# Attention values projected with tokens on partitions and moved by DMAs inside the chip; half layers of the router take four banks in turn

## Chip, core and metric

One core of one Trainium2 chip runs the whole kernel. The metric is the device time of one execution in microseconds (us): the median of the runs shown. PE is the matmul engine (TensorE), PEld its weight loads, DVE the vector engine, ACT the scalar engine, POOL GpSimd, SP the sync engine, which issues most DMAs. PSUM has eight banks of 512 fp32 columns; the kernel calls them `bank[0]` to `bank[7]`, the first four also `low`, the last two `high`.

## What is computed

One layer of a vision transformer in fp32: 64 images of 36 patches (2304 tokens), width 256, 16 heads of 16, 8 experts of hidden width 512 of which each token takes two, and one shared layer.

```python
h = silu(patches @ W1 + b1) @ W2 + b2                   # tokens, 768 -> 256 -> 256
n = layernorm(h)
q, k, v = (n @ w.T + b for w, b in (q, k, v))           # 16 heads of 16
h = h + softmax(mask(q @ k.T / 4)) @ v @ o_w.T + o_b    # causal, within an image
n = layernorm(h)
logits = gelu(n @ gw1 + gb1) @ gw2 + gb2                # router, exact gelu
gates = the two largest of softmax(logits), else 0
out = h + mlp(n, Ws1, Ws2) + sum_e gates[:, e] * mlp(n, We1[e], We2[e])
```

## The kernel before

All engines' programs are written out by hand, and semaphores order them. There are four stages.

**Attention with the embedding** runs in 22 steps, one for each group of 3 images (108 tokens; the last group has one image). `step_a(s)` is written once for each engine, `step_late(s)` for PE from step 15 (`LATE`) on. On PE step s holds `scores(s)`, then `probs_t(s - 1)` (transposes of the softmax), then `values(s - 1)`, then projections of keys and queries for a pair of groups (odd steps) or of values (even steps), then the output projection of a finished tile of 128 tokens (`project`). Between them stand parts of the embedding of the next 256 tokens (`embed_part`, table `EMBED_AT`), the second token layer (`token`), the transposes of the two layer norms (`norm1_t`, `norm2_t`) and, in late steps, the router's first layer for finished tokens (`hidden_ahead`). In between, the softmax of group s goes round the other engines: DVE adds the mask and takes the maximum, POOL subtracts, ACT takes exp, DVE sums, POOL multiplies.

**The values** take this way before: `own_values(p)` projects them for a pair of groups with channels on partitions, ACT (`act_values`) adds the bias `vbc` and writes each image twice side by side into `v_t`, PE (`values_two`) transposes every image and half of the channels into banks 0 to 3, and DVE (`dve_values`) multiplies by `half`, so that `v_two` holds, per image, 36 key rows for even heads and 36 for odd heads, the other head's columns zero. `values(g)` then multiplies the softmax with it. The bias lies in one row (`v_row`) and is turned to a column by four tiny matmuls at the start. `v_two` has two buffers, by the group's parity.

**Router.** 9 chunks of 256 tokens. For the first three (`AHEAD`) the hidden layer is made in late steps, half of a chunk (256 of 512 hidden channels) at a time in bank 4, and kept raw by ACT (`act_raw`); `act_gelu` applies gelu when all are there. For the others `route_hidden(j, half)` fills two banks, banks 2 and 3 or 0 and 1 in turn, and ACT applies gelu out of PSUM. `route_logits`, `logits_t` and `rank` follow two, three and four chunks behind; DVE picks two experts (`choose`) and computes the rows of a table in HBM (`slots`), and POOL scatters the tokens there, four indirect DMAs a chunk. Counting up all experts (`totals_done`) lets SP write padding rows behind each expert's tokens. The shared layer's chunks (`shared_hidden`, `shared_out`) fill PE meanwhile.

**Experts.** 43 tiles of 128 rows are loaded by SP, transposed (`rows_t`), multiplied (`up`, `down`) and scattered back; then the outputs are combined and the last shared chunks are made.

SP's queue is in order. In attention it holds the patches of chunk j (`load_patch`, three buffers, each waits until the chunk three before is embedded), then the weights of the later stages, `we1` (4 MB) last; `we2` (4 MB) follows when all `values` are done.

## Time and profile before

| what | us |
|---|---|
| three runs | 500.24, 501.91, 501.6 (median 501.6) |
| the profiled execution, its own time | 500.74 |
| its span in the profile | 498.9 |
| PE busy | 483.6 (97%), weight loads 425.0 (85%) |
| DVE, ACT, POOL busy | 258.3 (52%), 198.6 (40%), 207.0 (41%) |

The profile is of one execution. Its span is the time between the first and the last instruction of the core; 1.8 us lie around it. Busy shares are means over all stages. Matmuls are pipelined and their ends are modelled: a group of PE that shows 0.82 us may be followed after 0.65. True lengths are read from start to start. The profile counts two matmuls for one of the program, except for transposes, which count once.

### The profile page before, as it was taken

What the parts mean: (1) busy time and instruction counts of PE and PEld (TensorE: products, weight loads), DVE (VectorE), ACT (ScalarE), POOL (GpSimd) and SP (SyncE); (2) the same over time, 40 slices, a digit from 0 to 9 for tenths busy, and PEclk for the clock granted to TensorE, in tenths of its full rate; (3) what the DMA queues carried; (4) which work ended last, traced back from release to release, by engine and by line L of the source; (5) the groups of instructions that cost most, each with busy time, mean ns of one, the idle gap of its engine ahead of it and who ended that gap; (6) DMA issues with size and microseconds to landing.
All of it is one profiled execution on the core that took longest, in us unless ns stands there. A gap on an engine that the chain in (4) does not pass through costs nothing.

```text
span 498.9 us, 13880 instructions
## 1 busy us (share of the span) xinstructions
PE 483.6 (97%) x4735; PEld 425.0 (85%) x4736; DVE 258.3 (52%) x695; ACT 198.6 (40%) x509; POOL 207.0 (41%) x273
## 2 busy tenths in 40 slices
PE   7999999999999999998899988999999999999997
PEld 4887888888888888887677878999999999999886
DVE  1546775776667677666445681333333333333293
ACT  1133444354335445446644432343343343343221
POOL 1223565656466546545277750322322322322100
PEclk9999999999999999999999999999999999999999
DMA  8932002490000000000843342222222222221493
GB/s 260 278 87 66 1 10 59 123 407 5 1 1 3 1 3 3 2 3 1 340 191 110 110 167 63 64 79 73 64 73 76 64 81 69 64 79 39 131 356 115
DMA packets 36882, 46.45 MB, mean 93 GB/s; under 512 B 11233, under 2 KB 32770, under 8 KB 36450
## 3 DMA queue, kind: packets, MB, share of 16 engines
q1 hardware_dynamic: 31106, 34.37, 21.5%
q0 software_dynamic: 3792, 10.51, 6.1%
q10 hardware_dynamic: 1936, 0.92, 0.7%
q8 instruction: 32, 0.52, 0.5%
q14 instruction: 16, 0.13, 0.1%
HBM read 31.70 MB, written 14.08 MB: 92 GB/s over the span
## 4 chain that ended last, share of the span: by engine, by line
PE 89%; DVE 3%; SPq 2%; DMA 2%; issue 2%; ACT 1%; POOL 0%; DVEq 0%
PE low L960 15%; PE high L971 15%; PE high L613 10%; PE low L718 9%; PE bank L557 6%; PE low L654 6%; PE bank L902 5%; PE high L679 4%; PE low L710 3%; PE bank L587 3%; PE low L668 3%; PE low L696 2%; PE bank L718 2%; PE bank L950 2%; DMA arena<-in_patch 2%
## 5 line engine op out<-in xcount | busy, mean ns | idle before, releaser
L1699 POOL DMA_INDIRECT away<-routed,etok x43 | 48.8, 1134 | 123.0 <-DVE routed L1546 123.0
L960 PEld LDWEIGHTS low<-routed,arena 128*128 128x128 f32 x688 | 83.5, 192 | 2.9 <-issue 0.8
L960 PE MATMUL low<-routed,arena 128*128 128x128 f32 x688 | 83.8, 275 | 0.6 <-ACT routed L1165 0.6
L971 PE MATMUL high<-arena,routed 128*128 x344 | 81.2, 380 | 0.0
L971 PEld LDWEIGHTS high<-arena,routed 128*128 128x128 f32 x344 | 62.1, 190 | 6.7
L1173 ACT ACTIVATE routed<-low,be1c 128x128 f32<-128x128 f32 x172 | 49.0, 368 | 21.1 <-issue 19.3
L1546 DVE TENSOR_TENSOR routed<-high,arena 128x256 f32<-128x256 f32 x43 | 18.3, 425 | 75.2 <-PE high L971 75.2
L613 PE MATMUL high<-x_all,wattn 128*128 128x216 f32 (+1 forms) x264 | 50.9, 343 | 0.0
L1165 ACT COPY routed<-bank 128x256 f32<-128x256 f32 x43 | 16.0, 372 | 77.3 <-PE bank L950 77.3
L613 PEld LDWEIGHTS high<-x_all,wattn 128*128 128x128 f32 x264 | 45.7, 190 | 0.3
L557 PE MATMUL bank<-arena,tokw 128*128 128x256 f32 x168 | 42.6, 382 | 0.0
L1533 DVE COPY arena<-we 128x1024 f32 x43 | 29.8, 694 | 24.5 <-issue 23.5
L1016 ACT COPY arena<-high 72x432 f32<-72x432 f32 (+1 forms) x44 | 20.0, 504 | 55.5 <-PE high L679 55.5
L1691 POOL DMA_INDIRECT slots<-routed,slot_u x36 | 35.3, 980 | 13.9 <-issue 10.1
L1628 POOL TENSOR_TENSOR arena<-arena,smax 108x576 f32<-108x576 f32 (+1 forms) x22 | 25.4, 1154 | 36.8 <-DVE smax L1225 36.7
L1082 ACT ACTIVATE arena<-low,cols 128x256 f32<-128x256 f32 x60 | 23.4, 475 | 35.6 <-PE low L718 35.6
L1611 POOL TENSOR_SCALAR rstd<-mv 128x1 f32<-128x1 f32 x36 | 8.1, 225 | 65.4 <-DVE mv L1234 35.0
L718 PE MATMUL low<-x_all,ws 128*128 128x256 f32 x144 | 32.8, 381 | 0.0
L902 PE MATMUL bank<-ws,arena 128*128 128x256 f32 x144 | 32.6, 381 | 0.0
L654 PEld LDWEIGHTS low<-arena 32*108 32x108 f32 (+1 forms) x1024 | 26.1, 168 | 7.3 <-issue 4.7
L557 PEld LDWEIGHTS bank<-arena,tokw 128*128 128x128 f32 x168 | 29.4, 190 | 2.9 <-issue 0.3
L902 PEld LDWEIGHTS bank<-ws,arena 128*128 128x128 f32 x144 | 27.1, 190 | 3.6
(165 smaller groups left out, 783.5 us busy)
## 6 DMA issues: line engine op xcount, KB each, us to landing
routed<-slots SPq DMA_DIRECT2D x43, 132.0 KB, 2.2
we<-in_we SPq DMA_DIRECT2D x1, 4096.0 KB, 16.4
arena<-in_we SPq DMA_DIRECT2D x1, 4096.0 KB, 13.5
we<-away SPq DMA_DIRECT2D x9, 256.0 KB, 5.4
arena<-away SPq DMA_DIRECT2D x9, 256.0 KB, 5.9
out_acc<-resid SPq DMA_DIRECT2D x8, 256.0 KB, 6.4
slots<-pad SPq DMA_DIRECT2D x8, 132.0 KB, 1.8
ws<-in_ws SPq DMA_DIRECT2D x2, 512.0 KB, 6.9
```

Source lines behind the costliest of these rows:

```text
L557: last = mm(embed_bank(j, m)[:, m * CHUNK:(m + 1) * CHUNK], w1[:, k, m * P:(m + 1) * P], patch[j % PATCHES][:, k, :], start=k == 0, stop=k ...
L613: last = mm(bank[b][:, c * WIDE:c * WIDE + n], w[:, k, c * P:(c + 1) * P], x_all[:, k, p * WIDE:p * WIDE + n], start=k == 0, stop=k == CD - 1)
L654: last = mm(low[0:n, b, c * 2 * SEQ:(c + 1) * 2 * SEQ].rearrange("p (s k) -> p s k", s=2), q_pad[quad, c, at:at + n], km[quad, c, :, own * ...
L718: last = mm(banks[m // 2][:, at:at + CHUNK], w[:, k, m * P:(m + 1) * P], x_all[:, k, j * CHUNK:(j + 1) * CHUNK], start=k == 0, stop=k == C ...
L902: last = mm(bank[b][:, i * D:(i + 1) * D], gh[j % 2][:, c, i * P:(i + 1) * P], ws2[:, c, :], start=c == 0, stop=c == CH - 1)
L960: last = mm(bank[2 + G.par][:, c * P:(c + 1) * P], up_w[G.par][:, k, c * P:(c + 1) * P], xe_t[G.par][:, k, :], start=k == 0, stop=k == CD - 1)
L971: last = mm(bank[6 + G.par][:, 0:D], ehid_t[G.par][:, c, :], we2[:, ds(e * (CH * D) + c * D, D)], start=c == 0, stop=c == CH - 1)
L1173: last = nc.scalar.activation(ehid_t[G.par][:, c, :], bank[2 + G.par][:, c * P:(c + 1) * P], ACT.Gelu_apprx_tanh, bias=be1c[:, ds(e * CH + ...
L1533: V.tensor_copy(up_w[G.par].rearrange("p k n -> p (k n)"), we1[:, ds(e * (CD * HID), CD * HID)]).then_inc(S["upw_ready"], 1)
L1628: G_.tensor_tensor(p, p, spread_in(smax[0:n, :], [n, H, SEQ]), ALU.subtract).then_inc(S["diff_done"], 1)
L1691: G_.indirect_dma_start(out=a["slots"], out_offset=bass.IndirectOffsetOnAxis(ap=slot_u[:, 2 * t + k:2 * t + k + 1], axis=0), in_=routed[:, ...
L1699: G_.indirect_dma_start(out=away, out_offset=bass.IndirectOffsetOnAxis(ap=etok[G.r][:, 0:1], axis=0), in_=eout[G.r][:, :], in_offset=None) ...
```

## The change

* **Values.** `tile_values` projects a tile of 128 tokens (two in most even steps, table `VALUES_AT`) with the tokens as the stationary side, so that tokens come out on partitions, 256 columns a tile, in bank 1. DVE (`dve_values`) adds the bias row and writes even heads' columns into one half and odd heads' columns into the other half of `v_rows[t % 4]`, whose other columns POOL zeroed once. SP (`move_values`) then moves 36 rows of each image, or the pieces on both sides of a tile's edge, by two DMAs each from `v_rows` to `v_two`. `values` waits for these DMAs, `scores` for the biased values. `values_two`, `act_values`, `vbc`, `v_row` and `half` go.
* **Queue of SP.** Patch 1 stands ahead of `w2` and the bias row `b2r` (before: behind them and `v_row`); the small constants, which ACT's queue loaded before, follow behind them; `move_values` stands between patches and weights; `we1` is cut in eight.
* **Order in the steps.** Parts of the embedding, `norm1_t` and `values` trade places on PE.
* **Router.** `AHEAD` is 4, seven halves are made raw (`RAW`), and half h of a layer takes `half_bank(h)`, so the four banks go in turn; the shared layer goes on with this. `rank` stands ahead of the logits. On DVE `slots(i - 1)` stands ahead of `choose(i)` (before `slots(i - 2)`). ACT's table for gelu is loaded in the last step.
* **Experts.** `shared_out(3)` writes to bank 6, and the second tile's transposes are issued ahead of the loop.

```diff
-AHEAD = 3
+AHEAD = 4
+RAW = 2 * AHEAD - 1
+def half_bank(h):
+    return (h - RAW) % 4
+VALUES_AT = {1: (2,), 2: (3, 4), 4: (5, 6), 6: (7,), 8: (8, 9), 10: (10, 11), 12: (12,), 14: (13, 14), 16: (15, 16),
+             18: (17,)}
+V_ROWS = 4
+def v_pieces(g):
+    pieces = []
+    for i in range(rows_of(g) // SEQ):
+        at, end = g * NG + i * SEQ, g * NG + (i + 1) * SEQ
+        key = 0
+        while at < end:
+            n = min(end, (at // P + 1) * P) - at
+            pieces.append((i, at // P, at % P, key, n))
+            at, key = at + n, key + n
+    return pieces
...
             for k in range(KP):
                 load(w1[:, k, :], a["w1"][:, k, :], f"first{k}_in")
+            load_patch(1)
             load(w2, a["w2"], "w2_in")
             load(b2r, a["rows"][:, 0:D].broadcast_to([P, D]), "b2_in")
-            load(v_row[:], a["rows"][:, D:2 * D], "vrow_in")
-            load_patch(1)
+            load(const[:, 0:SMALL], a["const"][:, 0:SMALL], "const_in")
...
+            def move_values(g):
+                sp.wait_ge(S["v_ready"], (g * NG + rows_of(g) - 1) // P + 1)
+                wait(sp, S["pv_done"], g - 1)
+                for i, t, row, key, n in v_pieces(g):
+                    for s in range(2):
+                        load(v_two[g % 2][s * SEQ + key:s * SEQ + key + n, i, :, :].rearrange("p c n -> p (c n)"),
+                             v_rows[t % V_ROWS][row:row + n, s, :], f"v{g % 2}_in")
...
+            load_patch(3)
+            load_patch(4)
+            move_values(0)
+            move_values(1)
+            load_patch(5)
+            load_patch(6)
+            move_values(2)
+            move_values(3)
+            load_patch(7)
+            move_values(4)
...
+            for e in range(E):
+                move_values(10 + e)
+                load_we1(e)
+            for g in range(10 + E, GROUPS):
+                move_values(g)
...
+            def tile_values(ts, s):
...
+                pe.wait_ge(S["xnt_ready"], ts[-1] + 1)
+                pe.wait_ge(S["mask_done"], s + 1)
+                for t in ts:
+                    at = t % 2 * D
+                    for k in range(CD):
+                        last = mm(bank[1][:, at:at + D], x_all[:, k, t * P:(t + 1) * P], wv[:, k, :], start=k == 0,
+                                  stop=k == CD - 1)
+                    if t == ts[-1]:
+                        last.then_inc(S["v_done"], 1)
...
             def scores(g):
-                wait(pe, S["vtwo_ready"], g - 1)
+                if g > 0:
+                    pe.wait_ge(S["v_ready"], values_before(g))
...
-            def values_two(g):
...
             def values(g):
-                pe.wait_ge(S["vtwo_ready"], g + 1)
+                pe.wait_ge(S[f"v{g % 2}_in"], 16 * v_moved(g))
...
             def route_small(i):
+                rank(i - 4)
                 route_logits(i - 2)
                 logits_t(i - 3)
-                rank(i - 4)
 
             logits_t(0)
             pe.wait_ge(S["prep_dve"], 2)
-            for i in range(AHEAD + 1, CK):
-                for half in range(2):
-                    route_hidden(i, half)
-                if i == AHEAD + 2:
+            for i in range(AHEAD, CK):
+                route_hidden(i, 1)
+                if i + 1 < CK:
+                    route_hidden(i + 1, 0)
+                else:
+                    shared_hidden(0, 0)
+                if i == AHEAD + 1:
                     norm2_t(TT - 1)
                 route_small(i)
...
+            def dve_values(ts):
+                dve.wait_ge(S["v_done"], (0, *VALUES_AT).index(values_step(ts[0])) + 1)
+                for t in ts:
...
+                    at = t % 2 * D
+                    for s in range(2):
+                        own = slice(s * DH, (s + 1) * DH)
+                        last = V.tensor_tensor(
+                            v_rows[t % V_ROWS][:, s, :].rearrange("p (u n) -> p u n", n=2 * DH)[:, :, own],
+                            bank[1][:, at:at + D].rearrange("p (u n) -> p u n", n=2 * DH)[:, :, own],
+                            vbr.rearrange("p (u n) -> p u n", n=2 * DH)[:, :, own], ALU.add)
+                    last.then_inc(S["v_ready"], 1)
...
-            for i in range(CK + 1):
-                if i >= 2:
-                    slots(i - 2)
-                if i < CK:
-                    choose(i)
+            for i in range(CK):
+                if i >= 1:
+                    slots(i - 1)
+                choose(i)
```

PE in step 7, from its scores (L654) to the scores of step 8. L679 is `probs_t`, L557 an embedding part, L668 `values_two`, L595 `norm1_t`, L696 `values`, L606 `norm2_t`, L613 keys and queries, L587 a token layer.

Before:

```order
L654 MATMUL low<-arena 108x72 x24
L679 MATMUL high<-const,arena 72x108 x8
L557 MATMUL bank<-arena,tokw 128x256 x2
L668 MATMUL low<-const,arena 72x128 x6
L595 MATMUL bank<-const,xn 128x128 x2
L557 MATMUL bank<-arena,tokw 128x256 x2
L696 MATMUL low<-arena,v_two 32x36 x24
L606 MATMUL bank<-const,xn 128x128 x2
L613 MATMUL high<-x_all,wattn 128x216 x8
L587 MATMUL bank<-tokw,silu 128x256 x2
L654 MATMUL low<-arena 108x72 x24
```

Now:

```order
L721 MATMUL low<-arena 108x72 x24
L732 MATMUL high<-const,arena 72x108 x8
L619 MATMUL bank<-arena,tokw 128x256 x2
L657 MATMUL bank<-const,xn 128x128 x2
L619 MATMUL bank<-arena,tokw 128x256 x2
L749 MATMUL low<-arena,v_two 32x36 x24
L668 MATMUL bank<-const,xn 128x128 x2
L675 MATMUL high<-x_all,wattn 128x216 x8
L649 MATMUL bank<-tokw,silu 128x256 x2
L721 MATMUL low<-arena 108x72 x24
```

The six transposes of values are gone from between the embedding part and `norm1_t` (now L657); the rest keeps its order.

PE in step 16, a late step with no token layer behind it, from its transposes of the softmax to the scores of step 17. L718 (now L768) is the router's hidden layer, L710 (now L761) the output projection, L699 `tile_values`.

Before:

```order
L679 MATMUL high<-const,arena 72x108 x8
L718 MATMUL bank<-x_all,gw 128x256 x2
L668 MATMUL low<-const,arena 72x128 x6
L710 MATMUL low<-wattn,x_all 128x256 x2
L595 MATMUL bank<-const,xn 128x128 x2
L718 MATMUL bank<-x_all,gw 128x256 x2
L696 MATMUL low<-arena,v_two 32x36 x24
L606 MATMUL bank<-const,xn 128x128 x2
L613 MATMUL high<-x_all,wattn 128x216 x4
L654 MATMUL low<-arena 108x72 x24
```

Now:

```order
L732 MATMUL high<-const,arena 72x108 x8
L768 MATMUL bank<-x_all,gw 128x256 x2
L761 MATMUL low<-wattn,x_all 128x256 x2
L768 MATMUL bank<-x_all,gw 128x256 x2
L749 MATMUL low<-arena,v_two 32x36 x24
L657 MATMUL bank<-const,xn 128x128 x2
L668 MATMUL bank<-const,xn 128x128 x2
L699 MATMUL low<-wattn,x_all 128x256 x4
L721 MATMUL low<-arena 108x72 x24
```

`norm1_t` moved behind `values`, and two tiles of values stand directly ahead of the next scores.

DVE in the router, behind the first `choose`. L1256 (now L1317) is the last layer norm, L1388 (now L1449) begins `choose(1)`, L1408 to L1416 (now L1469 to L1477) are `slots(0)`.

Before:

```order
L1256 TENSOR_SCALAR xn<-resid,mv,rstd 128x256
L1388 TENSOR_REDUCE tokw<-high 128x16
L1390 MAX tokw<-tokw 128x8 x2
L1393 MAX_INDEX whose<-tokw 128x8 x2
L1395 CAST tokw<-whose 128x4
L1397 TENSOR_TENSOR tokw<-const,tokw 128x32
L1398 TENSOR_TENSOR tokw<-tokw 128x16
L1399 TENSOR_TENSOR run<-run,tokw 128x8
L1400 TENSOR_TENSOR run<-run,tokw 128x8
L1408 TENSOR_TENSOR place<-high,const 128x16
```

Now:

```order
L1317 TENSOR_SCALAR xn<-resid,mv,rstd 128x256
L1469 TENSOR_TENSOR place<-high,const 128x16
L1471 SCALAR_TENSOR_TENSOR routed<-tokw,home 128x2x8
L1474 TENSOR_TENSOR hot_place<-tokw,place 128x32
L1476 TENSOR_REDUCE slot_f<-hot_place 128x4
L1477 CAST slot_u<-slot_f 128x4
L1449 TENSOR_REDUCE tokw<-high 128x16
```

The slots of the first chunk moved from behind the second `choose` to ahead of it.

## Rows read from the trace of the kernel before

**Rows 1.** Windows: length, then busy us (instructions) of PE, PEld, DVE, ACT, POOL, PEclk, DMA, GB/s.

```profile
0.00:13.30 13.30, 9.54 (x28) 5.81 (x29) 2.41 (x6) 2.13 (x4) 2.03 (x8) 1.00 0.90 266
...
13.30:241.45 228.15, 222.05 (x3106) 191.41 (x3107) 147.64 (x325) 99.59 (x216) 119.02 (x182) 1.00 0.19 61
241.45:300.30 58.85, 56.58 (x324) 45.82 (x323) 36.40 (x194) 25.55 (x60) 37.16 (x40) 1.00 0.47 179
```

**Rows 2.** Groups by line: busy us, mean ns of one, idle before.

```profile
L668 PE MATMUL low<-const,arena 128*72 128x128 f32 x128 | 17.4, 273 | 0.0
L829 PE MATMUL low<-const,v_row 1*128 1x1 f32 x4 | 0.6, 250 | 0.0
...
L1230 DVE TENSOR_TENSOR tok<-bank,rows 128x256 f32<-128x256 f32 x17 | 7.0, 414 | 5.0 <-PE bank L587 4.7
```

**Rows 3.** Timeline of step 7: start us, busy us, engine, line, operation.

```profile
97.53 1.37 PE L654 MATMUL low<-arena 32*108 32x72 f32 x48
...
99.88 0.41 DVE L1239 TENSOR_SCALAR xn<-tok,mv,rstd 128x256 f32<-128x256 f32 x1
...
100.49 0.82 PE L668 MATMUL low<-const,arena 128*72 128x128 f32 x6
...
101.14 0.38 PE L595 MATMUL bank<-const,xn 128*128 128x128 f32 x2
...
101.36 1.03 PE L557 MATMUL bank<-arena,tokw 128*128 128x256 f32 x4
...
102.42 0.64 PE L696 MATMUL low<-arena,v_two 72*32 72x36 f32 x48
...
103.31 0.44 PE L606 MATMUL bank<-const,xn 128*128 128x128 f32 x2 [0.25 <-DVE xn L1256]
...
107.55 1.37 PE L654 MATMUL low<-arena 32*108 32x72 f32 x48
```

**Rows 4.** Chain of waits in step 7: start us, us, what.

```profile
103.75 2.92 PE high L613 x16
106.67 0.86 PE bank L587 x4
```

**Rows 5.** Waits: us in total, times, longest us.

```profile
PEld low L696 <- DVE v_two L1286: 7.0, 14, 1.2
```

**Rows 6.** Timeline of SP's queue: weights of the start, patch 7, pads.

```profile
0.70 3.33 SPq L461 DMA_DIRECT2D tokw<-in_w  x7
...
72.85 1.24 SPq L461 DMA_DIRECT2D arena<-in_patch  x2
...
286.42 9.46 SPq L498 DMA_DIRECT2D slots<-pad  x8
```

**Rows 7.** DMA issues: KB each, us from issue to landing.

```profile
slots<-pad SPq DMA_DIRECT2D x8, 132.0 KB, 1.8
...
slots<-idle_pad SPq DMA_DIRECT2D x1, 132.0 KB, 15.7
```

**Rows 8.** Timeline of PE at the start.

```profile
13.34 2.86 PE L557 MATMUL high<-arena,tokw 128*128 128x256 f32 x12 [2.23 <-DMA arena<-in_patch]
```

**Rows 9.** Timeline of PE at the end of attention.

```profile
239.94 0.62 PE L759 MATMUL bank<-arena,gw 128*8 128x256 f32 x8 [1.56 <-ACT arena L1065]
...
241.45 0.38 PE L870 MATMUL high<-const,pre 128*128 128x128 f32 x2
```

**Rows 10.** Timeline of the router: first places, first and last scatter, PE's end, first tile.

```profile
248.11 0.17 DVE L1408 TENSOR_TENSOR place<-high,const 128x16 f32<-128x16 f32 x1
...
249.32 1.21 POOL L1691 DMA_INDIRECT slots<-routed,slot_u  x1 [3.21 <-DVE slot_u L1416]
...
294.31 0.96 POOL L1691 DMA_INDIRECT slots<-routed,slot_u  x1 [0.30 <-issue]
294.41 3.62 PE L718 MATMUL low<-x_all,ws 128*128 128x256 f32 x16
...
300.31 0.41 PE L950 MATMUL bank<-const,routed 128*128 128x128 f32 x2 [2.28 <-DMA routed<-slots]
```

More of the change, by code:

```diff
@@ L711, in project, with quarter, hidden @@
                 last.then_inc(S["o_done"], 1)
[L713 to L720 removed]
+            def quarter(j, w, m, b):
+                at = m % 2 * CHUNK
+                for k in range(CD):
+                    last = mm(b[:, at:at + CHUNK], w[:, k, m * P:(m + 1) * P], x_all[:, k, j * CHUNK:(j + 1) * CHUNK],
+                              start=k == 0, stop=k == CD - 1)
+                return last
+            def hidden(j, w, half, b):
+                quarter(j, w, 2 * half, b)
+                return quarter(j, w, 2 * half + 1, b)
             def hidden_ahead(h, part):
@@ L730, in hidden_ahead @@
                     wait(pe, S["raw_ready"], h)
-                m = h % 2 * 2 + part
-                last = hidden(j, gw1, (bank[4], bank[4]), range(m, m + 1))
+                last = quarter(j, gw1, h % 2 * 2 + part, bank[4])
                 if part == 1:
@@ L825, in _ @@
             token(1)
-            pe.wait_ge(S["vrow_in"], 16)
-            pe.wait_ge(S["const_in"], 16)
-            for c in range(CD):
-                last = mm(bank[1][:, c:c + 1], v_row[0:1, c * P:(c + 1) * P], ident[0:1, 0:1], start=True, stop=True)
-            last.then_inc(S["prep_pe"], 1)
             embed(1, 1)
@@ L847, in _ @@
             last_step = GROUPS - 1
+            for part in range(2):
+                hidden_ahead(RAW - 1, part)
             scores(last_step)
             probs_t(last_step - 1)
-            values_two(last_step - 1)
-            values_two(last_step)
+            route_hidden(AHEAD - 1, 1)
             values(last_step - 1)
@@ L934, in _ @@
             for i in range(1, EARLY - 1):
+                for half in range(2):
+                    shared_hidden(i + 1, half)
                 shared_out(i)
-                shared_hidden(i + 2)
+            for half in range(2):
+                shared_hidden(EARLY, half)
             def expert_of(G):
@@ L992, in _ @@
                 if i + 1 < CK:
-                    shared_hidden(i + 1)
+                    for half in range(2):
+                        shared_hidden(i + 1, half)
                 shared_out(i)
@@ L1077, in act_logits @@
                     S["logit_out"], 1)
-            def gelu(out, function, bias, first):
-                for m in range(CH):
-                    at = m % 2 * CHUNK
-                    last = nc.scalar.activation(out[:, m, :], bank[first + m // 2][:, at:at + CHUNK], function,
-                                                bias=bias[:, m:m + 1])
-                return last
-            def act_keys_or_values(s):
-                if s % 2 == 0:
-                    act_values(s // 2)
-                elif s // 2 + 1 < PAIRS:
-                    act_keys(s // 2 + 1)
             def step_a(s):
@@ L1125, in _ @@
             act_keys(0)
-            act_values(0)
             act_exp(0)
@@ L1150, in act_shared @@
                 wait(act, S["so_done"], j - 1)
-                gelu(gh[j % 2], ACT.Gelu_apprx_tanh, bs1c, shared_bank(j)).then_inc(S["shgelu_done"], 1)
+                for m in range(CH):
+                    at = m % 2 * CHUNK
+                    last = nc.scalar.activation(gh[1 - j % 2][:, m, :],
+                                                bank[half_bank(2 * (CK + j) + m // 2)][:, at:at + CHUNK],
+                                                ACT.Gelu_apprx_tanh, bias=bs1c[:, m:m + 1])
+                last.then_inc(S["shgelu_done"], 1)
             act_logits(CK - 2)
```

271 lines of the change are left out of this document (130 added, 141 removed).

## The prediction

> **What bounds the kernel now.** I read the windows first [rows 1]. The reader is to see one bound: PE is busy 222.05 of 228.15 us while tokens are embedded and attended and 56.58 of 58.85 us in the router and the shared layers, with DVE, ACT and POOL far below, and with a granted clock of 1.00, the 2.4 GHz level. The experts behind it are as full. So work taken from PE is worth its whole length unless a wait takes its place, and work taken from ACT or DVE is worth nothing by itself. Next the groups by line [rows 2]: 128 transposes of values and four tiny ones of their bias stand on PE. One step of attention [rows 3] then gives the true lengths, from start to start, since the busy times overlap. The six transposes of step 7 take PE from 100.49 to 101.14, that is 0.65 us, 0.108 each. Matmuls of 216 and 256 columns come from the chain of waits [rows 4]: 2.92/16 = 0.183 and 0.86/4 = 0.215 us. Step 7 lasts 107.55 - 97.53 = 10.0 us.
>
> **The change, part by part.** All sums are against the profiled execution, 500.74 us, which holds a span of 498.9.
>
> *Transposes.* 128 x 0.108 = 13.9 us leave PE. PE has next to no idle time in this stage that could have hidden them, so all of it counts.
>
> *Projection.* Before, 11 pairs x 8 matmuls: 80 x 0.183 + 8 of 144 columns (0.122 in proportion) = 15.6 us. Now 18 tiles x 4 of 256 columns: 72 x 0.215 = 15.5. Nothing gained or lost. ACT's copies of the values go; they were off PE's path. POOL's zeroing of four buffers comes while it is nearly idle, 2.0 us in the first 13.3 [rows 1].
>
> *Waits for `v_two`.* PE's weight loads sat 7.0 us behind DVE in 14 steps [rows 5], but a load runs ahead of its matmul. In step 7 the matmul before ends at 101.36 + 4 x 0.215 = 102.22 and `values` starts at 102.42, so 0.2 is lost. I take 13 x 0.17 and 0.8 for the last group, 3.0 us. Bounds: 0 and 7.0. The wait that takes its place is for a DMA, below.
>
> *Waits for the second norm.* DVE's two multiplications stood ahead of it, between the transposes' end (101.14) and `values` (102.42); without them `xn2` comes about a microsecond earlier. The 0.25 us that step 7 shows at 103.31 [rows 3] stands in four steps: 1.0 us.
>
> *The moves.* 160 DMAs, 8 to a group (6 in some), of up to 36 rows of 1 KB, go through SP's queue, in order with patches and weights. No such move is in the trace of before. Issue: seven weight loads in 3.33 us, 0.48 each; two patch pieces in 1.24; eight pads, each with a register load, in 9.46, 1.18 each [rows 6]. I take 0.45 to 0.5, since nothing is loaded to a register here: 4 us a group in a step of 8 to 10 us. Landing: 1.8 us is the nearest row, and 15.7 the farthest, behind 5 MB of expert weights [rows 7]. I take 2 to 3. A group's buffer is free once `values` of two groups before is done, and it is needed two steps later, so 4 + 3 us stand against some 16. The tightest is group 4: its moves stand behind patch 7, which waits for the embedding of step 4, and are needed 8.1 us later (4.2 rest of that step, 3.9 of the next), against 1.24 + 3.8 + 2.2 = 7.2. So nothing, with up to 1.5 us at the other end. What is queued behind a late move: the next patch and `we1`, which has slack of steps.
>
> *New waits for DVE.* `scores` of the next step now waits for the biased values, since tile values lie in one of its banks. An addition on half of 256 columns lies between half of 0.41 and 0.41 us [rows 2]; I take 0.31, four for two tiles 1.24, plus 0.1 to 0.2 to get going. Behind tile values stand a projection and a token matmul (0.86 each) in most steps. Step 16 has neither: 1.4 us lost; step 18, one tile, 0.7; step 14, only a token ahead, 0.6; steps 2, 4, 8 and 10, where the residual stands behind the four additions on DVE and also gates `scores`, 0.2 each, 0.8. The transposes of `xn` lose 0.65 us of cover: in step 7 `xn` ended at 99.88 + 0.41 = 100.29 [rows 3], and with the six transposes gone PE asks for it at 100.49. That is 0.2 of slack; I take 1.0 us for the steps where it is less. Sum of the new waits: 4.5 us; bounds 0, and 3.5 plus the 11.7 of the first rival.
>
> *Start.* PE waits 2.23 us at 13.34 for patch 1 [rows 8]. It is now issued ahead of 384 KB, 1.4 us at the 266 GB/s of the start [rows 1]. The tiny transposes of the value bias go too, 0.6 [rows 2]. `w2` lands later but before the embedding ends. Both together 2.0 us; bounds 0.6 and 2.8.
>
> *End of attention.* PE waits 1.56 us at 239.94 for the second gelu [rows 9]. The last projection (0.86) now stands ahead of it. The softmax of the last group and gelu stay in series, so I count 0.7.
>
> *Router.* Let T be the first transpose of logits, 241.45 [rows 9]. POOL's first scatter starts at 249.32, T + 7.9, the 36th at 294.31, without a pause, 45.0 later; PE's own work ends at 294.41 + 3.46 = T + 56.4, and it then waits 2.28 us for the first tile, until T + 58.9 [rows 10]. Now `slots(0)` no longer stands behind `choose(1)`, and `rank(0)` stands ahead of the small work: PE reaches it after eight matmul pairs, T + 3.8, DVE starts the places at T + 4.2, and from there to a scatter took 249.32 - 248.11 = 1.2: T + 5.4, that is 2.5 us earlier. The totals come one shared layer (3.46) earlier, so the pads, which ended last before (286.42 + 9.46 = 295.9, [rows 6]), no longer do. That is worth another 0.5. PE has one half layer (1.73) less behind T and one more ahead of it. The first tile is then ready at T + 55.9, and PE at T + 54.7. Gain: 3.0 - 1.7 = 1.3 us. What is late next is POOL's scatters: of what PE still saves behind T nothing comes through.
>
> *Experts and end.* The same instructions; the early second `rows_t` hides in a stage that PE fills. Nothing.
>
> **Sum:** 13.9 + 3.0 + 1.0 + 2.0 + 0.7 + 1.3 - 4.5 = 17.4 us, so 483.3 for an execution like the profiled one. The median of the runs shown, 501.6, stands 0.9 above it, with 1.7 between the runs; I add 0.4 of it: **483.7 us**.
>
> **The rivals.**
>
> *First, the transposes were cover.* They fill PE while `xn` of the token norm is made, ahead of `norm1_t` in 18 steps. If DVE and POOL deliver it no earlier, each step waits the 0.65 us that it saved: 11.7 us, of which I counted 1.0, so 494.4. Half of it gives 489. For it: `xn` hangs on token, statistics, POOL and DVE in series, all started by PE's token matmul, whose distance shrinks, and the residual delays DVE in even steps. Against it: 0.2 us of slack in step 7, and values, which used to stand behind the wait, can't help.
>
> *Second, the halves pay nothing.* If ACT, which makes the gelus one after another, or DVE holds the first scatter at T + 7.9, the 3.0 us behind T are gone: 486.7. Against it: the row of DVE shows `choose(1)` ahead of `slots(0)` as the only reason for two of them.
>
> *Third, on the other side: the moves pace the stage.* Eight moves a group follow one another. Issued and landing one by one at the 1.8 us of a pad [rows 7] they take 14.4 us where a step takes 8.7: 20 steps x 5.7 = 114 us more, 598. It decides from 1.2 us per move on, where 20 x (9.6 - 8.7) eats the 17.4, and the eight pads came 1.18 apart. Against it: those carry a register load each, and the weight loads came 0.48 apart with many in flight. The Trainium skill, DMA: Bandwidth & Descriptors, speaks against this change: each DMA has a fixed part of about 2.0 us whatever its size (Anatomy of one DMA), and transfers under 64 KB are dominated by descriptors (Bandwidth). Charged one by one, 2.0 us would make 16 us a group and some 630 us by an estimate from that page; if it overlaps, as the rows of back-to-back loads show, the sum stands.
>
> **How the numbers follow.** The forecast 0.60, the first rival 0.20, the second 0.14, the third 0.06. Without the new waits it would be 479.2; with most of the first rival 492.5. The range is 479.0 to 492.5; it leaves out the third rival, the worst of the first and a little at the lower end. A measurement of this kernel can tell 0.3% (1.5 us) from no change. Slower takes the third rival, most of it: 0.05; within 0.3% would need it partly: 0.02; faster 0.93.
>
> **What would show it.** In the changed profile: no transposes of values; steps 7 and 8 near 8.9 and 8.3 us; gaps of about 1.4 us ahead of `scores` of step 17 and 0.7 of step 19; no wait of `values` for a DMA; SP issuing moves 0.5 us apart; embedding of patch 1 near 11.5; the first scatter 5.4 us behind the first transpose of logits, and a wait for the first tile of about 1.2 us. Waits of PE for `xn` in most steps would show the first rival, a first scatter at T + 7 or later the second, and waits of `values` for DMAs the third. I am wrong if the attention stage keeps more than half of the 14 us.

## The result, and the profile after

The changed kernel takes 487.64 us, the median of four runs (489.34, 485.96, 488.96, 486.33), beside 501.71 of the kernel before on the same chip: a ratio of 0.9726, interval 0.9679 to 0.9772. The forecast was 483.7 in a range of 479.0 to 492.5. Its direction and its main mechanism held; the gain is 14.1 us where 17 to 18 were expected. The runs lie at two levels, 486 and 489, and the granted clock tells them apart: their spans are 483.7 and 484.1 at a mean clock of 1.000, and 486.1 and 486.7 at 0.996. The profiled execution (489.34, span 486.1) is one of the slower two; of the 2.4 to 2.6 us between the spans, its profile shows 1.7 as work at half clock, and the rest stays open.

Windows up to T (now 231.48), and from there to the first tile; columns as in [rows 1].

```profile
13.30:231.48 218.18, 208.83 (x2957) 176.95 (x2957) 137.08 (x317) 83.91 (x193) 115.90 (x182) 0.99 0.30 83
231.48:288.17 56.69, 54.99 (x320) 45.01 (x316) 35.06 (x193) 25.71 (x60) 36.90 (x40) 1.00 0.51 194
```

PE is still the bound. The first window was 228.15 us long in [rows 1] and is 10.0 shorter, although a half layer of 1.7 us that stood behind T before is now in it. The clock in it is 0.99, which is new.

Timeline of PE, start of the program, then scores of steps 7, 8 and 9.

```profile
11.06 2.86 PE L619 MATMUL high<-arena,tokw 128*128 128x256 f32 x12
...
92.94 1.37 PE L721 MATMUL low<-arena 32*108 32x72 f32 x48
...
102.17 1.37 PE L721 MATMUL low<-arena 32*108 32x72 f32 x48
...
110.71 0.52 PE L721 MATMUL low<-arena 32*108 32x72 f32 x12
```

The wait of 2.23 us for patch 1 [rows 8] is gone: 11.06 for 13.34. Step 7 lasts 9.23 us for 10.0 [rows 3] and step 8 8.54; the forecast had 8.9 and 8.3.

Timeline around `values` of group 4, in step 5 (PE), and the eight moves of a later group (SP).

```profile
75.65 1.91 PE L619 MATMUL bank<-arena,tokw 128*128 128x256 f32 x8
78.82 0.64 PE L749 MATMUL low<-arena,v_two 72*32 72x36 f32 x48 [1.26 <-DMA v_two<-arena]
...
90.91 6.35 SPq L494 DMA_DIRECT2D v_two<-arena  x8
```

The tile view of the moves: count, shortest, median and longest ns, first and last start.

```profile
L494 SPq DMA_DIRECT2D v_two<-arena x160: 535/714/1431, 32.5 to 218.8; - x160
```

The wait of 1.26 us is the only one of PE for a move in all 22 steps. A move takes SP's queue 0.71 us, and eight with the spaces between them 6.35, where I had 0.45 to 0.5 and 4.

Timeline of step 18, where three engines are late one after another because of `norm1_t` (L657), which now stands behind `values` (L749).

```profile
197.00 1.25 POOL L1691 TENSOR_TENSOR arena<-arena,smax 108x576 f32<-108x576 f32 x1 [1.19 <-DVE smax L1286]
...
199.08 0.44 PE L657 MATMUL bank<-const,xn 128*128 128x128 f32 x2
...
199.56 0.37 ACT L1096 COPY x_all<-bank 128x256 f32<-128x256 f32 x1 [2.61 <-PE bank L657]
199.82 0.69 ACT L1078 ACTIVATE arena<-arena 108x576 f32<-108x576 f32 x1
200.03 0.41 PE L668 MATMUL bank<-const,xn 128*128 128x128 f32 x2 [0.51 <-issue]
200.27 1.03 PE L699 MATMUL low<-wattn,x_all 128*128 128x256 f32 x4
200.54 0.75 DVE L1324 TENSOR_REDUCE rsum<-arena 108x16 f32<-108x576 f32 x1 [3.31 <-ACT arena L1078]
201.50 0.36 DVE L1307 TENSOR_TENSOR resid<-low,resid 128x256 f32<-128x256 f32 x1
...
202.47 0.49 DVE L1349 TENSOR_TENSOR arena<-low,rows 128x128 f32<-128x128 f32 x2
203.17 1.37 PE L721 MATMUL low<-arena 32*108 32x72 f32 x48 [1.86 <-DVE arena L1349]
```

POOL ends at 198.25, but the exp (L1078) starts at 199.82, since ACT's queue has the copy of `xn` (L1096) ahead of it and that waits for PE. So sums (L1324), residual (L1307) and statistics are late on DVE, and the biased values (L1349), ready to start at 201.14 with the end of L699, start at 202.47. PE's `scores` wait 1.86 us, where I expected 0.7. Step 16 is alike (wait 1.40). The second norm (L668) loses 0.51: it waits for ACT to have copied the first norm's transposes.

Timeline behind that wait, then windows of the same stretch (columns as in [rows 1]).

```profile
204.47 1.52 PE L732 MATMUL high<-const,arena 108*72 108x108 f32 x8
205.79 1.94 PE L768 MATMUL bank<-x_all,gw 128*128 128x256 f32 x4
207.52 1.30 PE L761 MATMUL low<-wattn,x_all 128*128 128x256 f32 x4
```

```profile
203.00:204.40 1.40, 1.23 (x48) 1.26 (x48) 0.00 (x0) 0.00 (x0) 0.57 (x2) 1.00 0.16 45
204.40:206.00 1.60, 1.60 (x16) 1.53 (x10) 1.37 (x2) 0.00 (x0) 0.00 (x0) 0.58 0.08 23
206.00:207.80 1.80, 1.80 (x5) 1.44 (x5) 0.46 (x2) 1.23 (x3) 1.58 (x3) 0.50 0.00 0
207.80:210.00 2.20, 2.20 (x58) 1.71 (x58) 1.71 (x4) 0.93 (x3) 1.36 (x3) 0.94 0.03 7
```

The granted clock is at the 1.2 GHz level from 204.5 to 207.9. The four records of L768 (two matmuls of the program) take 1.73 us (205.79 to 207.52) instead of 0.86; in all 1.7 us are lost, half of the 3.4.

Timeline of the end of attention and of the router: PE, then POOL's first and last scatter, PE's end, the first tile.

```profile
229.70 0.44 PE L668 MATMUL bank<-const,xn 128*128 128x128 f32 x2 [1.00 <-DVE xn L1317]
...
231.48 0.44 PE L925 MATMUL high<-const,pre 128*128 128x128 f32 x2
...
237.04 1.21 POOL L1754 DMA_INDIRECT slots<-routed,slot_u  x1 [1.55 <-DVE slot_u L1477]
...
281.77 0.96 POOL L1754 DMA_INDIRECT slots<-routed,slot_u  x1 [0.30 <-issue]
...
283.78 3.62 PE L768 MATMUL low<-x_all,ws 128*128 128x256 f32 x16
288.17 0.41 PE L1018 MATMUL bank<-const,routed 128*128 128x128 f32 x2 [0.76 <-DMA routed<-slots]
```

The 1.56 us for the gelu [rows 9] became 1.00 for the second norm's `xn`. The first scatter stands at T + 5.56 (forecast 5.4, before 7.9 [rows 10]), the first tile at T + 56.69 (55.9, before 58.9).

### The profile page after: what moved, and what is told of

It reads as the page before. It is cut to its first block, busy times and chain, and to the rows that moved or that the text cites. A ratio compares the mean times of both kernels' runs of the same rounds, so it can differ in the third digit from the quotient of the medians.

```text
span 486.1 us, 13675 instructions
## 1 busy us (share of the span) xinstructions
PE 471.0 (97%) x4587; PEld 412.2 (85%) x4588; DVE 246.8 (51%) x686; ACT 183.8 (38%) x489; POOL 205.6 (42%) x277
## 4 chain that ended last, share of the span: by engine, by line
PE 82%; POOL 8%; issue 4%; DVE 3%; SPq 2%; DMA 2%; ACT 0%; DVEq 0%
PE low L1028 16%; PE high L1039 15%; POOL slots L1754 7%; PE high L675 6%; PE bank L619 6%; PE low L721 5%; PE low L768 4%; PE bank L963 4%; PE high L732 3%; PE low L761 3%; PE low L699 3%; PE bank L768 3%; PE bank L649 3%; PE low L749 2%; PE bank L1018 2%
## 5 line engine op out<-in xcount | busy, mean ns | idle before, releaser
L1691 POOL TENSOR_TENSOR arena<-arena,smax 108x576 f32<-108x576 f32 (+1 forms) x22 | 26.6, 1208 | 39.3 <-DVE smax L1286 39.1
L619 PE MATMUL bank<-arena,tokw 128*128 128x256 f32 x168 | 41.8, 383 | 0.0
L1698 POOL TENSOR_TENSOR arena<-arena,rsum 108x576 f32<-108x576 f32 (+1 forms) x22 | 25.4, 1153 | 21.1 <-DVE rsum L1326 20.8
L1324 DVE TENSOR_REDUCE rsum<-arena 108x16 f32<-108x576 f32 (+1 forms) x22 | 16.5, 751 | 33.9 <-ACT arena L1078 33.9
L675 PE MATMUL high<-x_all,wattn 128*128 128x216 f32 (+1 forms) x176 | 33.1, 341 | 0.5 <-ACT x_all L1096 0.5
L768 PE MATMUL low<-x_all,ws 128*128 128x256 f32 x144 | 33.0, 380 | 0.0
L721 PE MATMUL low<-arena 32*108 32x72 f32 (+1 forms) x1024 | 29.3, 257 | 3.6 <-DVE arena L1349 1.9
L619 PEld LDWEIGHTS bank<-arena,tokw 128*128 128x128 f32 x168 | 29.9, 190 | 3.0
L675 PEld LDWEIGHTS high<-x_all,wattn 128*128 128x128 f32 x176 | 30.7, 190 | 0.8 <-ACT x_all L1096 0.7
L768 PEld LDWEIGHTS low<-x_all,ws 128*128 128x128 f32 x144 | 27.0, 190 | 3.6
```

The source lines that it names most:

```text
L619: last = mm(embed_bank(j, m)[:, m * CHUNK:(m + 1) * CHUNK], w1[:, k, m * P:(m + 1) * P], patch[j % PATCHES][:, k, :], start=k == 0, stop=k ...
L675: last = mm(bank[b][:, c * WIDE:c * WIDE + n], w[:, k, c * P:(c + 1) * P], x_all[:, k, p * WIDE:p * WIDE + n], start=k == 0, stop=k == CD - 1)
L721: last = mm(low[0:n, b, c * 2 * SEQ:(c + 1) * 2 * SEQ].rearrange("p (s k) -> p s k", s=2), q_pad[quad, c, at:at + n], km[quad, c, :, own * ...
L768: last = mm(b[:, at:at + CHUNK], w[:, k, m * P:(m + 1) * P], x_all[:, k, j * CHUNK:(j + 1) * CHUNK], start=k == 0, stop=k == CD - 1)
L1691: G_.tensor_tensor(p, p, spread_in(smax[0:n, :], [n, H, SEQ]), ALU.subtract).then_inc(S["diff_done"], 1)
L1698: G_.tensor_tensor(p, p, spread_in(rsum[0:n, :], [n, H, SEQ]), ALU.mult).then_inc(S["norm_done"], 1)
```

## The experiments

They ran on four further chips: the changed kernel again, norm1_back, patch7_behind and three_edits on one, moves_split to patch1_late on the next, waits_filled, before_here and hidden_behind_values on the third, waits_filled_half on the fourth. On each of them the kernel before, too, has executions below 1.000, so spans are compared at the same mean clock. The reference at 1.000 is the pair of spans 483.7 and 484.1 above, called 483.9. It is from the first chip: at 1.000 the kernel before has spans of 497.8 to 498.9 on the four chips where it reached that clock, so differences to the reference are good to about half a microsecond.

**The changed kernel again**, as it is.

> The changed kernel itself, unchanged, so that the others stand beside it on one chip. Two levels are expected if the half clock is an accident of single executions: about 486.1 us with a mean granted clock of 1.000 and about 489.1 with 0.996, as in the first four executions. If it is a property of that chip alone, one level.

489.17 us (487.5 to 490.37), ratio 0.9724 (0.9687 to 0.976): the same result. Four spans of 486.9 to 487.4 at clock 0.993, two of 485.3 and 485.8 at 0.996, none at 1.000. The profiled one has half clock twice, from 185.8 and from 206.3, each within 2 us behind the end of a wait: those ahead of `scores` of step 17 (1.40 us, until 183.96) and of step 19 (until 204.66).

**The first norm back in its place**, in the late steps.

```diff
                 project(PROJECT_IN[s])
+                if s in TOKEN_IN:
+                    norm1_t(TOKEN_IN[s])
                 if s != GROUPS - 3:
                     hidden_ahead(s - LATE, 1)
                 values(s - 1)
-                if s in TOKEN_IN:
-                    norm1_t(TOKEN_IN[s])
```

> The late steps have norm1_t in its place of before, ahead of the second hidden_ahead. My theory: its new place behind values costs the waits at 169.35 (0.68, step 15), 179.83 (0.67, step 16) and 199.08 (0.73, step 18), and, since ACT holds its copy of xn (L1096) ahead of the exp of the step, 1.1 us of lateness of the exp, of which the waits ahead of the scores of steps 17 and 19 (1.56 and 2.03) have about 0.6 and 1.1. Gain 2 to 3.8 us against the unchanged kernel, exp in step 18 directly behind POOL, and no half clock behind step 18, because PE's longest wait is then below 1.1 us: one level near 483. Rival: xn isn't there in the old place now that the steps are shorter, PE waits for DVE L1300 there, and the time stays at 486 and 489. Second rival: the clock falls by chance and not after PE's wait; then the time falls but two levels 3 us apart stay.

483.43 us, ratio 0.9625 (0.9587 to 0.9663). Four of six spans are 480.3 to 480.7 at 1.000, that is 3.4 below the reference; two are 482.2 and 482.4 at 0.996. Timeline of its step 18:

```profile
195.35 0.38 PE L657 MATMUL bank<-const,xn 128*128 128x128 f32 x2
...
196.08 0.68 ACT L1078 ACTIVATE arena<-arena 108x576 f32<-108x576 f32 x1
...
197.09 0.44 PE L668 MATMUL bank<-const,xn 128*128 128x128 f32 x2
...
199.42 1.37 PE L721 MATMUL low<-arena 32*108 32x72 f32 x48 [1.02 <-issue]
```

PE doesn't wait for `xn` in the old place, the exp follows POOL directly (which ends at 196.05), and both waits shrink, to 1.14 and 1.02. The first rival falls. The clock still fell in two of six; neither was the profiled one, so behind which wait is not shown.

**Patch 7 behind the moves of group 4** in SP's queue.

```diff
-            load_patch(7)
             move_values(4)
+            load_patch(7)
             move_values(5)
```

> Only SP's queue differs: the moves of group 4 ahead of patch 7. My theory: a move occupies SP's queue for 0.78 us, not 0.48, so patch 7 (1.3) + 8 moves (6.3) + landing (2.2) = 9.8 us stood against the 8.1 there were. Now the eight moves end 1.3 us earlier or more, the wait of 1.26 us at 78.82 is gone, and the time falls by 1.2 to 1.4 us in fast executions. Rival: the moves land late because of the patch's own 786 KB in the DMA engines (not the queue's order), and then the wait stays over 0.6 us. Patch 7 itself gets up to 6 us later; if its embedding in step 10 waited for it, the time would not fall. Two levels stay in this kernel, as the waits of step 18 are untouched.

488.46 us, ratio 0.9717 (0.968 to 0.9755). The wait is gone. At clock 0.992 and 0.993 its four spans are 486.0 to 486.3 (before this edit 486.9 to 487.4): 1.0 us gained, a little under the forecast. The two at 1.000, 482.7 and 484.3, lie on both sides of the reference, and the medians differ by less than the spread of the runs; what shows the edit's effect is the wait, `values` starting at 77.48 for 78.82. Timelines of SP and PE:

```profile
59.34 7.57 SPq L494 DMA_DIRECT2D v_two<-arena  x10
69.27 1.32 SPq L494 DMA_DIRECT2D arena<-in_patch  x2
...
77.48 0.64 PE L749 MATMUL low<-arena,v_two 72*32 72x36 f32 x48
```

SP's queue was free from 67 on: these moves had been ready for long and stood behind a patch that waited for its buffer until 69.3. So it was the queue's order; the higher price of a move only made it show.

**These two and DVE's order**: in late steps the statistics of the residual stand behind the biased values.

```diff
                 if s in PROJECT_IN and s >= LATE:
                     dve_residual(PROJECT_IN[s])
                 if s in VALUES_AT:
                     dve_values(VALUES_AT[s])
+                if s in PROJECT_IN and s >= LATE:
+                    dve_stats(PROJECT_IN[s])
```

> Both edits, and a third: on DVE the addition of the value bias (L1349) stands ahead of the statistics of the residual (L1309, L1311, 0.6 us) in the late steps, and statistics behind the values. My theory: 1.3 (patch 7) + 2 to 3.8 (norm1_t) + 0.6 in steps 16 and 18 each, less what norm1_t has already taken there, so 4 to 5.5 us in all: 481 to 482.5, one level, clock 1.000. The waits ahead of the scores of steps 17 and 19 fall to about 0.8 and 0.5. Rival: the rest of the waits are bound by the softmax chain (POOL, ACT, DVE in series), so DVE's order gives nothing beyond the two edits together.

481.96 us, ratio 0.9593 (0.9559 to 0.9628), spans 479.2 to 480.3 at 1.000 in five of six. Their median, 479.6, is 4.3 below the reference, and 3.4 + 1.0 is known from the two. DVE's order gave next to nothing: the wait of step 19 went from 1.02 to 0.74, that of step 17 stayed at 1.14. The rival holds for this edit.

**The moves cut in two.**

```diff
-            pieces.append((i, at // P, at % P, key, n))
+            h = n // 2
+            pieces.append((i, at // P, at % P, key, h))
+            pieces.append((i, at // P, at % P + h, key + h, n - h))
```

> Every move cut in two by rows (18 and 18 of 36): 16 DMAs to a group, the same bytes. Theory A: a move costs SP's queue 0.78 us whatever it carries, so a group takes 12.5 us where a step takes 8.4 to 10; values wait for DMAs in every step from step 3 or 4 on, and 20 steps x (12.5 - 9.0) = 70 us are added: about 556. That would be the third rival of the prediction, at twice the count. Theory B: the price goes by rows, 0.4 us for half of them, and the time stays at 486 to 489.

554.56 us, ratio 1.1057 (1.1014 to 1.1099). The tile view of the moves and the waits (total us, times, longest):

```profile
L496 SPq DMA_DIRECT2D v_two<-arena x320: 542/698/1439, 32.4 to 288.1; - x160
```

```profile
PE low L751 <- DMA v_two<-arena: 48.6, 18, 8.6
```

Half the bytes, the same price. So the third rival is real, and its point (1.2 us for what was one move) is passed at 2 x 0.70 = 1.4. The kernel is 67 us slower, and 48.6 of that are waits for moves. I take the rest for work at half clock, which I did not separate: a mean clock of 0.945 over a span of 553.7 is 61 us at the half level, and that costs at most 30.

**The transposes back as dead weight**: `spare(g)` transposes a constant six times (twice for the last group) where `values_two` stood, 128 in all; nobody reads them.

```diff
+            def spare(g):
+                pe.wait_ge(S["mask_done"], min(g + 2, GROUPS))
+                for u in range(rows_of(g) // SEQ * CD):
+                    nc.tensor.transpose(low[0:2 * SEQ, u // OWN, u % OWN * P:(u % OWN + 1) * P], ident[:, 0:2 * SEQ],
+                                        ident[:, :])
```

> 128 transposes are put back on PE as dead weight, of a constant, in the places of the old ones, with nobody waiting for them. My theory: PE's work counts in full, 128 x 0.108 = 13.9 us, less what they cover: 1.26 us of the DMA wait at 78.82, 0.5 at 40.88, and a little of the late steps' waits. So 11.5 to 13.5 us more than without them: 498 to 500 us at clock 1.000. Rival (the prediction's first): the transposes were cover, PE waits for xn or the softmax anyway, and they cost under 7 us: under 493.

501.26 us (497.88 to 502.77 in ten runs), ratio 0.9984 (0.9954 to 1.0015). Two spans of 495.6 and 495.7 at 1.000 are 11.8 above the reference. So the 128 transposes covered about 2 of their 13.9 us; 1.45 of it is seen: the wait for `xn` at 40.9 (0.50) is gone with them, and the one for the moves is 0.31 for 1.26. The first rival of the prediction falls: taking the transposes away is worth nearly its length.

Its profiled execution (clock 0.993) has half clock twice, behind the wait ahead of `scores` of step 19 and behind the one below, the shortest that has half clock behind it in the traces here (moves_split aside). Timeline and window:

```profile
241.00 0.62 PE L668 MATMUL bank<-const,xn 128*128 128x128 f32 x2 [1.13 <-DVE xn L1329]
```

```profile
241.20:244.50 3.30, 3.30 (x16) 1.61 (x16) 1.03 (x3) 0.96 (x4) 0.89 (x2) 0.50 0.86 357
```

**Slots late** on DVE, as before the change.

```diff
-            for i in range(CK):
-                if i >= 1:
-                    slots(i - 1)
-                choose(i)
+            for i in range(CK + 1):
+                if i >= 2:
+                    slots(i - 2)
+                if i < CK:
+                    choose(i)
```

> Only DVE's order in the router: slots(i - 2) behind choose(i - 1), as before the change. My theory: POOL's 36 scatters without a pause set the first tile, so what the first one loses comes through in full: choose(1) takes about 2 us of DVE, and PE gives it its logits 4.7 us behind the first, so the first scatter goes from T + 5.6 to T + 7.5 to 8, and the first tile with it, 1.9 to 2.4 us: 488 to 488.5 at clock 1.000. Rival: the halves in four banks gave the gain behind T and the order of DVE none: the same time.

491.82 us, ratio 0.981 (0.9778 to 0.9841): 2.8 us more than same_again at clock 0.993. Timeline: T, the first scatter, the first tile.

```profile
233.34 0.44 PE L925 MATMUL high<-const,pre 128*128 128x128 f32 x2
...
241.61 1.21 POOL L1755 DMA_INDIRECT slots<-routed,slot_u  x1 [4.25 <-DVE slot_u L1477]
...
292.22 0.41 PE L1018 MATMUL bank<-const,routed 128*128 128x128 f32 x2 [0.18 <-DMA routed<-slots]
```

T + 8.27 and T + 58.88: the first scatter 2.7 later, the first tile 2.2, which is where it stood before the change (T + 58.86). The gain up to the first tile comes from this order, not from the four banks.

**Patch 1 late** at the start.

```diff
-            load_patch(1)
             load(w2, a["w2"], "w2_in")
             load(b2r, a["rows"][:, 0:D].broadcast_to([P, D]), "b2_in")
+            load_patch(1)
```

> Patch 1 behind w2 and the bias row in SP's queue, as before the change. My theory: 384 KB at 266 GB/s are 1.4 us, the embedding of patch 1 starts at 12.5 instead of 11.06, and all behind it with it: 1.4 us more, 487.5 at clock 1.000. Rival: the other 0.9 of the 2.3 us gained at the start comes from the order too, and it costs 2.3 us.

490.35 us, ratio 0.9791 (0.9767 to 0.9815); one span at 1.000, 485.5, 1.6 above the reference. The embedding starts at 12.81 for 11.06, 1.75 later. The order is worth 1.6 to 1.75. The rest of the 2.3, from 13.34 to 12.81, is not the bias transposes, which stood behind this point. It is an earlier patch 1: PE waits for its DMA in both traces. One difference ahead of it is the load of `v_row` in SP's queue (timeline of the kernel before), so that patch 1 was issued at 4.95 and is at 4.53 here; whether this is all of the 0.53, no run separates.

```profile
4.56 0.34 SPq L461 DMA_DIRECT2D v_row<-in_rows  x1
```

The bias transposes themselves took PE from 17.85 to 18.38 in the kernel before. Without them the changed kernel waits for `xn` of the first tokens, which it did not before. PE's timelines, before and changed:

```profile
17.85 0.60 PE L829 MATMUL low<-const,v_row 1*128 1x1 f32 x4
```

```profile
19.00 0.44 PE L657 MATMUL low<-const,xn 128*128 128x128 f32 x2 [0.55 <-DVE xn L1300]
```

The embedding part behind that starts at 19.28 for 21.56, again 2.28 earlier: taking the bias transposes away gained nothing here, as the first rival would have it.

**The waits filled**, first with too much.

```diff
                     tile_values(VALUES_AT[s], s)
+                if s in (16, 18):
+                    for i in range(8 if s == 18 else 6):
+                        mm(bank[7][:, 0:D], x_all[:, 0, 0:P], wv[:, 0, :], start=True, stop=True)
```

> The changed kernel with dead matmuls of 256 columns into an unused bank where PE waits for the biased values: six behind tile_values in step 16 (1.30 us of the 1.56), eight in step 18 (1.73 of the 2.03). They lie inside the waits, so nothing else moves. My theory: the granted clock falls to the 1.2 GHz level directly behind these two waits and because of them, 1.5 to 1.7 us each time. Then no half clock behind scores of steps 17 and 19, and the executions lie at one level, spans near 484 with clock 0.997 or above, where same_again had 485.3 to 487.4 with 0.993 to 0.996. Rival: the half clock comes by the chip's own doing, wherever PE is, as the kernel before has it in some executions too; then the spread and the mean clock stay as in same_again.

488.05 us (487.78 to 488.63), ratio 0.9709 (0.9687 to 0.9732). All five executions have clock 1.000, with spans of 485.5 to 486.4, 1.6 to 2.5 us above the reference, since twice the dead work that I had stated went in. Then half of it, `range(4 if s == 18 else 3)`:

> As waits_filled, with the amount mended: a matmul of the program counts twice in the profile and takes 0.43 us, so six and eight of them were 2.6 and 3.5 us where I had meant 1.30 and 1.73, and stuck out of the waits by 1.0 and 1.4. Now three and four, 1.30 and 1.73 us, which fit inside 1.56 and 2.03. My theory: half clock gone as in waits_filled (1.000 in all), and no time added: spans of 483.7 to 484.3 and times near 486.2, all executions at the lower level of the changed kernel, where same_again had 487.5 to 490.4. Rival: less dead work leaves the clock falling in some executions, then some lie at 0.996 and 1.7 us higher.

485.49 us (484.97 to 486.15), ratio 0.9667 (0.964 to 0.9694), spans 482.7 to 483.9, five at 1.000 and one at 0.999. Its windows, and those around the same waits in the changed kernel of same_again:

```profile
180.00:190.00 10.00, 9.53 (x137) 8.17 (x138) 5.54 (x15) 4.50 (x11) 4.52 (x7) 1.00 0.08 22
200.00:210.00 10.00, 9.77 (x146) 8.51 (x145) 5.96 (x16) 4.42 (x12) 5.01 (x7) 1.00 0.10 28
```

```profile
180.00:190.00 10.00, 8.18 (x77) 6.92 (x78) 5.49 (x15) 3.51 (x8) 4.55 (x7) 0.83 0.08 22
200.00:210.00 10.00, 7.62 (x121) 6.26 (x120) 4.42 (x11) 3.56 (x8) 5.65 (x9) 0.83 0.09 25
```

Seven matmuls that compute nothing make the kernel 3.7 us faster by the medians (on another chip; by the ratios 0.9667 for 0.9724), though the kernel before was below 1.000 in all nine of its executions beside waits_filled and in eight of eleven beside this one. The half clock came from PE's idleness in these two places.

**The kernel before, traced where it is below 1.000.**

> The kernel before, for a trace of it on this chip, where eight of thirteen of its executions showed a mean clock below 1.000. If the half clock needs a long wait of PE ahead of it, it stands behind the 1.56 us wait for the gelu at the end of attention, its longest in the middle of the program; if it comes anywhere, the waits are not its cause.

503.58 us at clock 0.993. Timeline and window:

```profile
239.60 0.62 PE L759 MATMUL bank<-arena,gw 128*8 128x256 f32 x8 [1.56 <-ACT arena L1065]
240.15 1.58 PE L710 MATMUL low<-wattn,x_all 128*128 128x256 f32 x4
```

```profile
241.00:243.00 2.00, 2.00 (x7) 1.53 (x6) 1.16 (x4) 2.00 (x7) 0.05 (x1) 0.50 0.76 328
```

Here too half clock stands behind a long wait, the one of [rows 9], which ran at 1.00 in the execution profiled first. The 0.993 holds a second stretch, behind the wait for the first tile, which ran at 1.00 in the first one too:

```profile
301.46 0.41 PE L950 MATMUL bank<-const,routed 128*128 128x128 f32 x2 [2.09 <-DMA routed<-slots]
```

```profile
302.20:305.50 3.30, 3.30 (x9) 2.63 (x8) 0.00 (x0) 0.15 (x1) 0.00 (x0) 0.50 0.31 82
```

**The fourth edit**: in steps 16 and 18 the second `hidden_ahead` stands behind `tile_values`, and ACT's copy of it at the step's end.

```diff
-                if s != GROUPS - 3:
+                if s != GROUPS - 3 and s not in VALUES_AT:
                     hidden_ahead(s - LATE, 1)
...
-                if s == GROUPS - 3:
+                if s == GROUPS - 3 or s in VALUES_AT:
                     hidden_ahead(s - LATE, 1)
```

> The three edits and a fourth: in steps 16 and 18 the second hidden_ahead (0.86 us of PE) stands behind tile_values instead of ahead of values, and ACT's copy of it behind its attention copies. My theory: it covers the waits ahead of the scores of steps 17 and 19, 1.29 and 0.90 us, so 0.86 + 0.86 are gained at clock 1.000: spans of 477.8 to 478.2, times near 480.2. Rival: values(s - 1), which now comes 0.86 earlier, waits for ACT's copy of the softmax or the DMAs instead, and nothing is gained.

480.43 us, ratio 0.9569 (0.9544 to 0.9594), spans 478.0 to 478.2 in four of five, 1.4 below three_edits. The waits ahead of `scores` are 0.27 and 0.32 now, and no other wait of PE is longer than in three_edits. This is the fastest version tried: 7 us below the changed kernel, 4.3% below the one before.

## Why the prediction was right, and where it was short

PE's idle time ahead of T, from start to start less the matmuls' own lengths (0.216 us for 256 columns, and so on), grouped by what follows it, in us:

| ahead of | before | after | change | forecast |
|---|---|---|---|---|
| embedding of patch 1 | 2.4 | 0.0 | -2.4 | -1.4 |
| `values` | 5.0 | 4.3 | -0.7 | -3.0 |
| `scores` | 2.5 | 6.2 | +3.7 | +3.5 |
| `norm1_t` | 0.9 | 1.6 | +0.7 | +1.0 |
| `norm2_t` | 1.6 | 2.8 | +1.2 | -1.0 |
| `route_logits` | 1.8 | 0.6 | -1.2 | -0.7 |
| `probs_t` | 1.1 | 0.3 | -0.8 | 0 |

The rows are good to a few tenths. Their total, with the places that are not listed, follows from T, which came 9.97 us earlier (241.45 to 231.48). The 128 transposes (13.9) and the bias (0.5) left PE ahead of T, a half layer (1.7) came, and half clock cost 1.7: that alone would be 11.0 earlier. So PE's idle time ahead of T grew by about 1.0, where the forecast had 1.6 of gain. In spans, the 17.4 of the forecast lost 2.6 on these waits, 1.7 on the clock and 0.9 in the router, and gained 0.7 in the experts: 12.9, and 498.9 - 486.1 is 12.8.

* **Transposes, -13.9: right.** dead_transposes gives 11.8 back, and 2 of cover.
* **Waits for `v_two`, -3.0: mis-sized**, -2.0. The -0.7 of the table holds the new wait of 1.3 for the moves. I counted 0.17 in every step as a wait, but step 7 still loses 0.10 between L619 and L749 (96.40 + 0.86 = 97.26 to 97.36) with nothing to wait for.
* **The moves, "So nothing, with up to 1.5 us at the other end": the other end came**, 1.26. Two steps of the working failed: 0.45 to 0.5 us of issue, from weights of another shape, is 0.71; and the race of group 4 (1.24 + 3.8 + 2.2 against 8.1) is lost with it: 1.3 + 6.35 + 1.8 = 9.4, where the 1.8 is what is left to 78.82. Each DMA has a price on the queue that did not depend on its size here: 0.71 us, and 0.70 for half the rows. The Trainium skill, DMA: Bandwidth & Descriptors (Anatomy of one DMA), gives about 2.0 us of fixed cost for one DMA that GpSimd issues, most of it until the landing is confirmed; charged to SP's moves one by one that would be 16 us for eight, an estimate from that page. SP's queue was through with eight in 6.35, so such a part overlaps between them.
* **Scores, 3.5: right in sum, 3.7, wrong in its parts.** Step 16: 1.40 as forecast. Step 18: 1.86 for 0.7, since I let DVE be ready for the values and did not ask who is late when `norm1_t` moves: ACT's exp. Steps 2, 4, 8 and 10 show no wait of 0.2. Behind step 14 the timeline shows 0.27 for 0.6.
* **Second norm, -1.0: wrong sign**, +1.2. The four waits of 0.25 went, but `norm1_t` directly ahead costs 0.51 in steps 16 and 18, which no step of mine had, and 1.00 came at 229.70. `norm1_back` shows the first. The order of PE in step 16 stood there to be read.
* **End of attention, -0.7:** the gelu's 1.56 gave way to 1.00.
* **Start, -2.0: near in sum, 2.3, wrong in its parts.** The queue's order gave 1.6 to 1.75 for 1.4, an earlier patch 1 for other reasons 0.5 that no term had, and the bias transposes 0 for 0.6: a wait of 0.55 for `xn` took their place.
* **Router, -1.3:** about -0.4. The first tile came 2.2 earlier behind T, not 3.0: the first scatter was right to 0.2 us, but the 0.5 for the pads did not come, and the tile follows the last scatter by 6.4 us, 6.0 before. The half layer ahead of T costs 1.7 as forecast.
* **Experts, nothing: 0.7 gained.** From the first tile to the end of the span were 198.6 us and are 197.9. The kernel before waited 0.55 us for ACT ahead of the second tile (at 306.73, L960); the transposes issued ahead of the loop took this wait away.
* **The clock: not foreseen.** Half clock costs 1.7 us a stretch: one stretch in half of the first four executions, one or two in all six of same_again. What I called a lost 1.4 us can cost 1.7 more.

Of the rivals, the first is refuted but for 2 of 13.9 us (dead_transposes) and the 0.5 of the bias, and the second by a first scatter at T + 5.56. That the sum came within 4 us of the median is in part luck: of the smaller terms, the new waits and the start came out right only as sums, and the second norm had the wrong sign. The third does not decide here but would at twice the count. What stays open: what the 0.71 us of a move against 0.48 of a weight load consist of, and why the clock falls behind such a wait in some executions and not in others. It does so in the kernel before too; on the first chip only its profiled execution has a clock on record (1.000).

## What to carry to other kernels

A small DMA on a queue has a price of its own: count the DMAs, multiply by the measured time on the queue, and look what stands ahead of them waiting for something else. When an instruction moves on one engine, look at its consumer's queue: what stands there behind it is late too. And once an engine is full to 97%, the few waits of over a microsecond are worth removing first, since the clock may charge for them again.

## What the runs showed of the hardware

Behind waits of PE of 1.1 to 2.1 us (1.13 in dead_transposes, 2.09 in before_here) the granted clock fell to the 1.2 GHz level for over 3 us, in some executions and not in others of the same kernel, and each time took about 1.7 us. With the two waits ahead of `scores` filled by dead matmuls the mean clock was 0.999 or 1.000 in all of eleven. The Trainium skill, TensorE: Matmul & The Clock Gate (Part 1: The HAM clock gate), says that this gate knows two states, full and half, and nothing between. The trace agrees: 1.00 and 0.50 inside one stretch, and the values between are windows that straddle the change.
